# Attention across heads: order of fetches and empty rows on SyncE's queue, and division of the norm's small operations between GpSimd and VectorE

**Trace summary.** The page is one execution under the profiler, slowest core; times in us unless marked ns, Lnnn a source line. Parts: engine busy times, 40 slices in busy tenths (PEclk is TensorE's granted clock), DMA queues, the critical chain, the costliest instruction groups (busy, mean ns, idle before and its releaser), DMA issues.

```text
span 1243.8 us, 28863 instructions
## 1 busy us (share of the span) xinstructions
PE 1004.9 (81%) x9560; PEld 785.6 (63%) x9560; DVE 744.4 (60%) x2060; ACT 698.9 (56%) x2110; POOL 757.2 (61%) x1122
## 2 busy tenths in 40 slices
PE   2799988989889864999994588887888735999991
PEld 0455555555555533999993367666766634999990
DVE  1477878777778833444442378677987842444444
ACT  1367777867767742555552366555666532555560
POOL 6754457657657235565664567769998654565661
PEclk9999999999999976999996589789988966999996
DMA  7999980000000003676666999940000014667657
GB/s 259 390 389 389 347 274 14 11 10 13 15 12 15 12 21 120 195 197 194 197 200 237 383 389 390 370 80 12 14 16 19 18 35 132 192 197 205 196 172 203
DMA packets 121849, 203.15 MB, mean 163 GB/s; under 512 B 13280, under 2 KB 67224, under 8 KB 121574
## 3 DMA queue, kind: packets, MB, share of 16 engines
q1 hardware_dynamic: 107750, 182.25, 45.1%
q0 software_dynamic: 9728, 16.95, 4.0%
q10 hardware_dynamic: 4224, 2.10, 0.6%
HBM read 76.72 MB, written 127.65 MB: 164 GB/s over the span
## 4 chain that ended last, share of the span: by engine, by line
PE 27%; POOL 25%; issue 18%; DVE 12%; SPq 12%; ACT 3%; DMA 3%; POOLq 1%; ACTq 0%; DVEq 0%
POOL rows_out L781 13%; SPq L408 6%; PE bank L983 5%; SPq L718 5%; PE bank L1365 4%; PE bank L1326 3%; PE bank L1286 3%; POOL rows_in L637 3%; POOL SETTLE L780 3%; PE bank L1281 2%; DMA PT<-rows_out 2%; PE bank L1307 2%; DVE NMP L1521 2%; PE bank L1344 1%; PE bank L520 1%
## 5 line engine op out<-in xcount | busy, mean ns | idle before, releaser
L806 ACT ACTIVATE QT<-bank,B 128x128 f32<-128x128 f32 x704 | 201.1, 368 | 178.8 <-PE bank L829 178.7
L781 POOL DMA_INDIRECT rows_out<-Y,XI x176 | 174.7, 993 | 90.3 <-POOL SETTLE L780 83.8
L1464 ACT ACTIVATE PT<-bank 128x512 f32<-128x512 f32 x320 | 187.8, 602 | 69.2 <-PE bank L1307 68.9
L829 PE MATMUL bank<-XIT,PT 128*128 128x128 f32 x1408 | 191.7, 280 | 0.6 <-issue 0.2
L840 PE MATMUL bank<-W,QT 128*128 x1408 | 186.5, 276 | 1.3 <-ACT QT L806 1.3
L829 PEld LDWEIGHTS bank<-XIT,PT 128*128 128x128 f32 x1408 | 174.3, 195 | 2.7 <-issue 1.5
L924 POOL TENSOR_TENSOR PT<-PT 128x512 f32<-128x512 f32 x128 | 157.2, 1262 | 28.2 <-ACT PT L1026 27.9
L840 PEld LDWEIGHTS bank<-W,QT 128*128 128x128 f32 x1408 | 171.0, 192 | 1.6 <-issue 1.6
L637 POOL DMA_INDIRECT rows_in<-XG,POS x128 | 126.8, 991 | 46.7 <-issue 35.8
L1326 PE MATMUL bank<-KT,QT 48*128 48x384 bf16 (+3 forms) x512 | 124.4, 315 | 5.1 <-DVE NMP L1517 1.9
L1519 DVE TENSOR_REDUCE PX<-bank 128x4 f32<-128x512 f32 x128 | 88.1, 690 | 63.1 <-PE bank L1307 62.3
(11 more groups left out here) (195 smaller groups left out, 2063.0 us busy)
## 6 DMA issues: line engine op xcount, KB each, us to landing
rows_in<-XI SPq DMA_DIRECT2D x32, 3120.0 KB, 29.9
PT<-in_w_dram SPq DMA_DIRECT2D x176, 256.0 KB
XI<-rows_in SPq DMA_DIRECT2D x176, 65.0 KB
W<-in_w2pack_dram SPq DMA_DIRECT2D x4, 1536.0 KB, 15.1
PT<-rows_out SPq DMA_DIRECT2D x24, 256.0 KB, 6.8
rows_in<-XI SPq DMA_DIRECT2D x2, 1560.0 KB, 32.1
rows_out<-Y,XI POOLq DMA_INDIRECT x176
X<-in_h_dram SPq DMA_DIRECT2D x8, 256.0 KB, 5.2
```

The lines of the kernel that those rows point to most:

```text
L781: pool.indirect_dma_start(out=rows_out, out_offset=bass.IndirectOffsetOnAxis(ap=XI_I[:, u, D + 1:D + 2], axis=0), in_=Y[:, u % 4, :], in_o ...
L806: a = act.activation(HT[:, u % 2, c, :], psH[u % 2][:, c * P:(c + 1) * P], ACT.Gelu, bias=B1[:, bass.ds(e * FC + c, 1)])
L829: mm = pe.matmul(psH[u % 2][:, c * P:(c + 1) * P], W1[:, u, c * P:(c + 1) * P], XIT[:, u % 2, :], start=True, stop=True)
L1464: act.activation(PT[:, m % PT_SLOTS, :], psB[m % 2][:, :], ACT.Exp, scale=float(D) ** -0.5).then_inc(exp_done, 1)
```

**Timings so far.**

- time, median of 3 (lowest to highest): 1249.82 us (1246.37 to 1250.75)
- profiled execution: time, span: 1245.59 us, 1243.8 us
- busy over the span: PE, DVE, ACT, POOL: 81%, 60%, 56%, 61%
- chain that ended last: POOL, SP queue, DVE: 25%, 12%, 12%
- attention across heads: about 664 to 1010 us of the span

**Computes.**

```python
x = L0_attn_a_h                                   # (8, 512, 128) float32
x = x + attn_a(_layernorm(x), ...)                # causal attention, 16 heads of 8
x = x + ffn(_layernorm(x), ...)                   # 24 experts, top 2, 128 -> 512 -> 128, adds its own input
x = x + attn_b(_layernorm(x), ...)                # the stage of the change
x = x + ffn(_layernorm(x), ...)                   # the same experts again

def _layernorm(x, axis=-1, eps=1e-05):
    m = jnp.mean(x, axis=axis, keepdims=True)
    v = jnp.var(x, axis=axis, keepdims=True)
    return (x - m) / jnp.sqrt(v + eps)

def attn_b(x, ...):                               # every token attends across its own 16 heads
    q = (x @ Wq + bq).reshape(B, T, H, Dh)
    kv = ((x @ Wdown + bdown) @ Wup + bup).reshape(B, T, H, 2 * Dh)
    k, v = jnp.split(kv, 2, axis=-1)
    ...
    att = jnp.einsum('bthd,btgd->bthg', q, k) / jnp.sqrt(jnp.float32(Dh))
    att = jax.nn.softmax(att, axis=-1)
    out = jnp.einsum('bthg,btgd->bthd', att, v).reshape(B, T, D)
    return out @ Wout + bout
```

**Change tried.** SyncE now issues the fetches of groups 0 to 3 ahead of the first chunk of empty rows, and each later chunk follows a fetch three groups ahead of it instead of one. Of the four small operations of each deviation VectorE takes two (add epsilon, negate the mean), in place on its own statistics, and GpSimd keeps the power and one product. GpSimd's `1 + rstd` (`keep_more`) moves to VectorE, one slot later. VectorE's first two operations of the choice (the first waits for TensorE's logits) move from the middle of slot 4g+2 to its end, where the other four stood; the first part of the second norm's statistics moves a slot earlier.

```diff
--- before.py
+++ after.py
@@ -186,6 +186,10 @@
         r_pow = sem("r_pow")
         r_rstd = sem("r_rstd")
         r_more = sem("r_more")
+        f_eps = sem("f_eps")
+        r_eps = sem("r_eps")
+        bf_pow = sem("bf_pow")
+        br_pow = sem("br_pow")
         r_xg = sem("r_xg")
         r_xg2 = sem("r_xg2")
         r_xadd = sem("r_xadd")
@@ -462,6 +466,29 @@
             group = slice(par * GT, (par + 1) * GT)
             deviation(pool, n, MEAN[:, group, :], RSD[:, group], SHIFT[:, group], f_var, f_pow, f_rstd)
 
+        def add_eps(dve, n, stats, var_done, done):
+
+            dve.wait_ge(var_done, n + 1)
+            dve.tensor_scalar(stats[:, :, 0], stats[:, :, 0], -1.0, None, ALU.mult)
+            dve.tensor_scalar(stats[:, :, 1], stats[:, :, 1], EPS, None, ALU.add).then_inc(done, 1)
+
+        def power(pool, n, stats, rsd, shift, eps_done, power_done, done):
+
+            pool.wait_ge(eps_done, n - GROUPS + 1)
+            pool.tensor_tensor(rsd, stats[:, :, 1], NHALF[:, :], ALU.pow).then_inc(power_done, 1)
+            pool.wait_ge(power_done, n - GROUPS + 1)
+            pool.tensor_tensor(shift, stats[:, :, 0], rsd, ALU.mult).then_inc(done, 1)
+
+        def group_power(pool, n, par):
+
+            group = slice(par * GT, (par + 1) * GT)
+            power(pool, n, MEAN[:, group, :], RSD[:, group], SHIFT[:, group], f_eps, bf_pow, f_rstd)
+
+        def route_power(pool, n):
+            wait(pool, r_xg, n)
+            wait(pool, r_xadd, n)
+            power(pool, n, MEG, RSG[:, :], SHG[:, :], r_eps, br_pow, r_rstd)
+
         def route_stats(dve, n, T0, i):
             if i == 0:
                 wait(dve, r_var, n)
@@ -605,11 +632,11 @@
             if i == 3:
                 dve.tensor_copy(POS[:, par, :, :], POSF[:, :, :]).then_inc(r_pos, 1)
 
-        def keep_more(pool, n):
-
-            wait(pool, r_xadd, n)
-            pool.wait_ge(r_rstd, n + 1)
-            pool.tensor_scalar(RSG1[:, :], RSG[:, :], 1.0, None, ALU.add).then_inc(r_more, 1)
+        def keep_more(dve, n):
+
+            wait(dve, r_xadd, n)
+            dve.wait_ge(r_rstd, n + 1)
+            dve.tensor_scalar(RSG1[:, :], RSG[:, :], 1.0, None, ALU.add).then_inc(r_more, 1)
 
         def keep_scaled(act, n, T0):
 
@@ -760,9 +787,9 @@
                 fetch(sp, ph, g, 0)
                 if ph == 0:
                     fetch(sp, ph, g, 1)
-                    if 1 <= g <= GROUPS // 2:
+                    if 3 <= g <= GROUPS // 2 + 2:
                         sp.wait_ge(f_refill, 2)
-                        empty_rows(sp, 1, g - 1)
+                        empty_rows(sp, 1, g - 3)
                 if ph == 1 and g >= SEND_LAG:
                     send_group(g - SEND_LAG)
             if ph == 1:
@@ -927,24 +954,21 @@
             def slot(T, s, g):
                 if exists(T + 1):
                     products(T + 1, (s + 1) % RING)
-                if s % GT == 0:
-                    if 1 <= g + 1 < GROUPS:
-                        group_deviation(pool, GROUPS + g + 1, (g + 1) % 2)
-                    if routed(g - 2):
-                        route_numbers(pool, GROUPS + g - 2, g % 2, GT * (g - 2))
-                    if 2 <= g + 2 < GROUPS:
-                        combine(pool, 0, g + 2, g % 2)
+                if s % GT == 0 and 1 <= g + 1 < GROUPS:
+                    group_power(pool, GROUPS + g + 1, (g + 1) % 2)
+                if s % GT == 3 and routed(g - 1):
+                    route_power(pool, GROUPS + g - 1)
+                if s % GT == 0 and routed(g - 2):
+                    route_numbers(pool, GROUPS + g - 2, g % 2, GT * (g - 2))
+                if s % GT == 0 and 2 <= g + 2 < GROUPS:
+                    combine(pool, 0, g + 2, g % 2)
                 if s % GT == 1 and routed(g - 3):
                     route_settle(pool, GROUPS + g - 3)
-                if s % GT == 3 and routed(g - 1):
-                    wait(pool, r_xadd, GROUPS + g - 1)
-                    route_deviation(pool, GROUPS + g - 1)
-                    keep_more(pool, GROUPS + g - 1)
                 if s % GT > 0 and routed(g - 3):
                     rows = (((0, 0), (0, 1), (1, 0)), ((1, 1), (2, 0), (2, 1)), ((3, 0), (3, 1)))[s % GT - 1]
                     route_send(pool, GROUPS + g - 3, (g - 3) % 2, rows)
 
-            group_deviation(pool, GROUPS, 0)
+            group_power(pool, GROUPS, 0)
             over_eights(slot)
 
         def attb_pe(pe):
@@ -1082,8 +1106,6 @@
                     dve.wait_ge(b_prod, 4 * (T + 1))
                     wait(dve, b_ex, T - 1)
                     dve.tensor_reduce(ATT[:, s % 2], PROD[:, s % 2], AX.X, ALU.add).then_inc(b_att, 1)
-                if s % GT == 2 and routed(g - 2):
-                    route_top(dve, GROUPS + g - 2, 0)
                 if exists(T):
                     dve.wait_ge(b_att, T + 1)
                     dve.tensor_reduce(AMX[:, s % 2, :], ATT[:, s % 2], AX.X, ALU.max, negate=True).then_inc(b_max, 1)
@@ -1100,8 +1122,6 @@
                     dve.wait_ge(b_red2, T)
                     wait(dve, b_wv, T - 2)
                     dve.reciprocal(ARS[:, V % 2, :], ASUM[:, :]).then_inc(b_rs, 1)
-                if s % GT == 2 and routed(g - 2):
-                    route_top(dve, GROUPS + g - 2, 1)
                 if exists(T - 2):
                     dve.wait_ge(b_sum, T - 1)
                     dve.wait_ge(b_rs, T - 1)
@@ -1116,15 +1136,23 @@
                     if g + 2 == 1:
                         combine(dve, 0, 1, 1)
                     dve.wait_ge(f_done, g + 3)
+                    dve.wait_ge(b_xs, max(GT * (g + 1), 0))
                     for i in range(6):
                         group_stats(dve, GROUPS + g + 2, GT * (g + 2), g % 2, i)
+                    add_eps(dve, GROUPS + g + 2, MEAN[:, g % 2 * GT:g % 2 * GT + GT, :], f_var, f_eps)
+                if s % GT == 1 and routed(g - 1):
+                    dve.wait_ge(b_x, GT * (g - 1) + 2)
+                    route_stats(dve, GROUPS + g - 1, GT * (g - 1), 0)
                 if s % GT == 2 and routed(g - 2):
-                    for i in range(2, 6):
+                    for i in range(6):
                         route_top(dve, GROUPS + g - 2, i)
                 if s % GT == 2 and routed(g - 1):
                     dve.wait_ge(b_x, GT * g)
-                    for i in range(6):
+                    for i in range(1, 6):
                         route_stats(dve, GROUPS + g - 1, GT * (g - 1), i)
+                    add_eps(dve, GROUPS + g - 1, MEG, r_var, r_eps)
+                if s % GT == 0 and routed(g - 2):
+                    keep_more(dve, GROUPS + g - 2)
                 if s % GT == 3 and routed(g - 2):
                     for i in range(6, 12):
                         route_top(dve, GROUPS + g - 2, i)
@@ -1133,6 +1161,7 @@
             dve.wait_ge(f_done, 1)
             for i in range(6):
                 group_stats(dve, GROUPS, 0, 0, i)
+            add_eps(dve, GROUPS, MEAN[:, 0:GT, :], f_var, f_eps)
             over_eights(slot)
             dve.wait_ge(b_x, TILES)
 
```

**Estimate beforehand.** The prediction took SyncE's queue to bound the first 13 slots and GpSimd to limit the gain in the later ones. It summed 36 + 10 - 1 = 45 us to 1205 us, range 1183 to 1229.

**After the run.** Run time went down by 3.6%.

The changed kernel takes 1203.93 us (median; before, in the same comparison, 1248.74): a ratio of 0.9635, 95% interval 0.9602 to 0.9668, so about 45 us less. The profiled span falls from 1243.8 to 1195.9 us. All of the 47.9 us lie in attention across heads: its last tile is reduced at 935.0 us instead of 983.4, and what follows takes 260.9 us against 260.4.

What follows compares the result with a forecast made beforehand.

Steps and rivals of the forecast that it cites:

- The bound of the early slots: First 13 slots of attention across heads: SyncE's queue bounds them, each fetch lying behind a chunk of empty rows.
- The term of 36 us for the fetches: First 13 slots of attention across heads: with four fetches ahead, 8 us a tile instead of 10.8, about 36 us less.
- The term of 10 us for choice and norm: Later slots: most of VectorE's 24.2 us wait for logits covered, about 2 us a group off GpSimd; 10 us in all.
- GpSimd as the bound of the later slots: Later slots: GpSimd, busy 46.15 of 50 us, bounds the gain from moving the wait for the logits.
- The 1 us lost to VectorE's new operations: VectorE's small operations taken over from GpSimd: they cost 1 us, subtracted in the sum.
- A misread row: Attention across heads: tile 13 reduced at 824.57 us, so 10.8 us a tile before it and 8.8 for the last 18.
- The empty rows: SyncE's queue: they begin some 15 us later and end near 820 us, before the scatters of later chunks need them.
- the forecast's way to a slower end: Empty rows, begun later, hold fetches of groups 5 to 7 and slow scatters; new VectorE operations lengthen slots: 1258 us, slower 0.03.

**Why the prediction was right in its total and wrong in its terms.**

The time forecast, 1205 us, was met (1203.93). The main cause of the 45 us is that three limits stood one behind the other, and the change eased all three: the fetches behind the empty rows on SyncE's queue, then VectorE's wait for the logits in the middle of its slot, then GpSimd's own load. By the profiled spans the new order of the fetches alone gives 16.6 us (1243.8 to 1227.2), moving the first two operations of the choice of experts to the end of the slot gives another 13.6 (1213.6), and dividing the norm's small operations between GpSimd and VectorE, on top of both, 17.7 (1195.9). The measured ratios agree: 0.9893, 0.9772, 0.9635, or some 13, 15 and 17 us; the median times give the last step 12. Alone, the choice's move gave nothing (0.9996) and the norm's division cost half a per cent (1.0051).

That the total was met to about 1 us is luck: the forecast was 36 us for the fetches, 10 for choice and norm and 1 lost, and two errors of about 20 us cancelled. By place the forecast was closer than by cause: of the 48.4 us by which the last tile comes earlier, 33.9 are there at tile 14, and 14.5 come after it.

- **The bound of the early slots** was named rightly: fetches behind the empty rows. With the queue's order alone changed, all four of GpSimd's waits for fetches (29.7 us) are gone. But these weren't worth their length: the kernel gained 13 to 17 us.
- **The term of 36 us for the fetches failed.** It assumed that once the fetches are there, the early slots run at 8 us a tile. With the order of the fetches alone changed, 17.4 us are left at the last tile: at tile 10 VectorE now waited 9.08 us for the logits instead of 1.60, and over the whole stage 37.1 us instead of 24.2. The wait had been small before because VectorE came late. From maximum to maximum the tiles up to 14 then take 8.7 us each; a rate of 7.7 is reached only with the choice moved as well, and there the changed kernel is 33.9 us ahead, with the fetches alone 18.6.
- **The term of 10 us for choice and norm failed the other way.** They are worth 31 us by the spans (26 by the times), on top of the fetches. I had looked for their gain in the later slots only; about half of it, 15.3 us, is there by tile 14, in slots where before the fetch hid the wait.
- **GpSimd as the bound of the later slots** was right, but only once the choice has moved. With the fetches and the choice moved (1215.48 us), GpSimd runs about 98 us almost without a wait and VectorE waits 12.4 us for its products after tile 0; the norm's division takes 1.8 us a group from GpSimd, some 15 over the eight groups, and that wait falls to 2.1. With a second power put on GpSimd behind each deviation of the changed kernel, it went back to 1221.25 us. Without the choice's move the same relief is worth nothing (1229.12 us against 1230.15 with the fetches alone).
- **The 1 us lost to VectorE's new operations** was too small: the changed kernel has 40 of them, 0.16 us each when undisturbed, so 6.4 us, and they take 12.7 us in all, as some of them stand while GpSimd's products run. How much of that lies on the path was not measured.
- **TensorE's clock** was not thought of. Its mean granted clock over the stage rose from 0.86 to 0.95 of full speed, and its busy time fell from 240.0 to 221.9 us for the same matmuls; with the fetches alone neither moved (0.86, 240.6). How much of the 45 us came this way was not separated.
- **A misread row**: the reduction at 824.57 us that I took for tile 13 is tile 14's, since GpSimd multiplies for tile 14 at the head of slot 13, ahead of the first scatter. So the early rate before was 10.0 us a tile, not 10.8, and the later one 9.3, not 8.8. The sum multiplied the difference to 8 us by 13 tiles and got 36; with the rate and the count as they are it gives 28.
- **The empty rows** begin 6.7 us later (672.45 instead of 665.79), not the 15 forecast. The DMA engines stay busy until about 823 us, near the 820 forecast for the end of the empty rows, and GpSimd waits for no fetch: the forecast's way to a slower end, in which they hold the fetches of groups 5 to 7, did not come about.

**What to carry to other kernels.**

A wait that is short in the profile may be short only because its engine comes late to it: before taking away the wait in front, ask for every later one on that engine how long it would be if the engine came early. Parts of a change that lie one behind the other don't add up: a part that gives nothing or even costs alone can be worth a third of the gain once the others are in, so it shouldn't be dropped on its own run. And moving small operations from a loaded engine to another paid here only where that engine was the one that others waited for.

**What the runs showed of the hardware that was not expected.**

VectorE's operations on 128x4 values, 0.16 us undisturbed, can stand until a whole run of GpSimd's operations is over. In the kernel with the new order of the fetches and the choice moved, VectorE's rows and then GpSimd's in the same stretch:

```profile
925.57 7.03 DVE L591 TENSOR_SCALAR EXP<-EXPD 128x4 f32<-128x4 f32 x1
932.51 0.17 DVE L593 TENSOR_TENSOR RUN<-RUN,bank 128x24 f32<-128x24 f32 x1
```

```profile
922.62 4.93 POOL L924 TENSOR_TENSOR PT<-PT 128x512 f32<-128x512 f32 x4
927.49 0.20 POOL L498 COPY XG<-DEST 128x8 int32<-128x8 int32 x1
927.64 4.92 POOL L924 TENSOR_TENSOR PT<-PT 128x512 f32<-128x512 f32 x4
934.46 1.04 POOL L637 DMA_INDIRECT rows_in<-XG,POS  x1 [1.89 <-DVE POS L606]
```

The operation starts inside the third of the first four products and ends with the last of the second four, at 932.60 against 932.56 us: it got through at none of the boundaries between them, but only when GpSimd had nothing more to do at once. The Trainium skill, SBUF — State Buffer, section "Who interferes with whom", says that VectorE and GpSimd share a port pair as an exclusive lock, which VectorE's scalar operations need in their two-port mode, and that the second to come blocks until the first has finished its instruction. The trace agrees that it blocks, but in these rows for the rest of one product, five more and a copy, 7.03 us, and not for one instruction; in which mode the operation ran no run shows.

It isn't always so. With the norm's division alone, a negated mean got through after one product, while GpSimd's run of four went on to 797.61 us:

```profile
794.06 1.13 DVE L472 TENSOR_SCALAR MEG<-MEG 128x4 f32<-128x4 f32 x1
```

```profile
792.69 4.92 POOL L951 TENSOR_TENSOR PT<-PT 128x512 f32<-128x512 f32 x4 [3.19 <-ACT PT L1050]
```

Most of the delayed ones among the norm's operations took 0.6 to 1.3 us, no more than about one product, and a few 3.7 to 5.6 us, to the end of a run. What decides between the two was not found.

In the rows at 925.57 us the stall costs VectorE less than it seems: its next reduction needs the second four products anyway, and only eight small operations, 1.1 us, come late between them. GpSimd's next scatter waits 1.89 us for the last of these.
